# Eight of fifteen key and query transfers issued by ScalarE's queue instead of SyncE's, in a two-layer transformer kernel

## The chip, the cores and the metric

The kernel runs on one core of a Trainium2 chip. The metric is the device time of one execution in microseconds, the median of several runs. A core has five engines that each follow their own instruction list: TensorE (PE) multiplies matrices, VectorE (DVE), ScalarE (ACT) and GpSimd (POOL) work element by element, and SyncE (SP) mostly issues transfers. A transfer (DMA) is issued by an instruction on an engine's queue and then carried out by 16 DMA engines. The engines meet only at semaphores.

## The reference

The input is `x` of 32 sequences, 256 tokens each, 128 features. Two layers follow, each an attention block and a mixture-of-experts block, both with a layer norm ahead and a residual around them:

```
x = x + _L0_attn_ref(_layernorm(x), ...)   # 16 heads of 8 features, causal mask, softmax, output projection
x = x + _L0_ffn_ref(_layernorm(x), ...)    # 8 experts, the best 2 per token, relu, hidden width 256
x = x + _L1_attn_ref(_layernorm(x), ...)   # the same attention with other weights and mask value
x = x + _L1_ffn_ref(_layernorm(x), ...)    # 8 experts, the best 2 per token, silu(x w0) * (x w1), wo
```

What concerns the change is in the attention: for each sequence, `scores = q k / sqrt(8)` for 16 heads of 256 x 256, masked, then softmax, then the product with `v`.

## The kernel before

A batch is one sequence of 256 tokens. Each layer first runs its attention over the 32 batches, then the experts over 72 granules of 256 picked rows. The attention is a software pipeline (`pipeline` calls `attention` for each step and each of 12 slots): in step i a slot may work on batch i (`b0`), i-1 (`b1`), and so on up to i-7. Every engine runs the same list of steps and slots and keeps only its own work of each slot, so the order on an engine is fixed by the program text. `after(engine, semaphore, batch, ...)` makes the engine wait until the named work on that batch is done.

Queries and keys are used in two halves, a rounded one and the remainder, so that TensorE's fast float format keeps its accuracy. For a batch b0, ScalarE writes the high halves in slot 5 (line 783, `halves`, semaphore `a_qk_hi_ok`), VectorE the low halves (line 1282, `a_qk_lo_ok`). From these, transfers within the on-chip memory build two stacks: `q_stack` (three copies of 32 partitions) and `kz`, in which the keys of every head lie in their own eight rows, with zeros elsewhere. `kz` takes twelve transfers, for `part` 0, 1 and 2 and for four head slots `c`; parts 0 and 1 read the high half, part 2 the low half. `q_stack` takes three. All fifteen add to one semaphore per ring place (`stacks_in`, three places), and the count of fifteen is what `stacks_done` waits for. In the kernel before, SyncE issues all fifteen: eight of `kz` (line 474), three of `q_stack` (line 430), four of `kz` (line 474). It may start when the high halves are there and when TensorE has done the last transposed scores of the batch that had the ring place before (`a_st_ps`, all twelve units, done in slot 8). The stack of b0 is first read in slot 6 of the next step.

The scores are computed twice. From slot 6 of the next step to slot 5 of the one after, TensorE computes them with a query in each row, for the row maximum (lines 907 and 909, twelve units), and VectorE reduces them (line 1231, `neg_max`). From slot 9 of step i+2 to slot 8 of step i+3, TensorE computes them transposed (line 936, units u = 0 to 11, into two alternating banks) and ScalarE takes the exponential (line 736, `probs`). Unit u of line 936 has to wait until ScalarE has done unit u-2, since the bank is the same. GpSimd applies the causal mask (line 643), TensorE multiplies with `v` (line 950). In slot 10 ScalarE copies a transposed row block for the router (line 803, `rt`), and in slot 11 TensorE multiplies it with the gate (line 1031), which waits for that copy (`r_rt_ok`). That is there for b5, that is from step 5 of a layer on.

Of the kernel before, what the change touches and what calls it, by code (L numbers as in the profile page):

```python
# [148 lines left out]
def build(nc, w, x_dram, out_dram):  # L149
    BATCHES = x_dram.shape[0]  # L150
    with ExitStack() as ctx:
# [179 lines left out]
        kz_zero, causal_ok, no_floor = sem("kz_zero"), sem("causal_ok"), sem("no_floor")  # L331
        b_v_wide, b_v_ps, b_out_ok = sem("b_v_wide"), sem("b_v_ps"), sem("b_out_ok")
        dve_chain, pool_chain = sem("dve_chain"), sem("pool_chain")
        pool_passed, dve_passed, sp_passed = sem("pool_passed"), sem("dve_passed"), sem("sp_passed")
        stored = sem("stored")
        block = ctx.enter_context(nc.Block())

# [14 lines left out]
        def after_norms(eng, s, first, second, layer):  # L352

            done = layer * (BATCHES + LAG) + 1
            if first.exists:
                eng.wait_ge(s, first.number + done)
            elif second.exists:
                eng.wait_ge(s, second.number + LAG + done)
            else:
                eng.wait_ge(s, first.number + done)  # L360

        def tiles(b):
            return X[:, bass.ds(b.number * TILES, TILES), :]
# [31 lines left out]
        def _(sp):  # L395
# [37 lines left out]
            for layer in range(2):  # L433
                base = layer * BATCHES

                def step(at, slot):
                    b = at(0)
                    if layer and b.exists:
                        if b.least == 0:
                            early_rows_written(0)  # L440
                        if b.least == RING:
                            sp.wait_ge(F["raw_ok"], GRANULES)
                            load_up(raw_up, w["up"][1][0], up_in)
                            sp.wait_ge(F["y_ps"], GRANULES)
                            load_down(1)
                            for r in range(RING):
                                sp.wait_ge(written[r], 32 * (GRANULES // RING))
                        after(sp, combined, at(1), 1, 1, 0)
                        sp.sem_inc(sp_passed)
                        if b.least == 0:  # L450
                            sp.wait_ge(table_ok, 1)
                        for s in range(PICKS):
                            sp.dma_start(y_back[:, s, :, :], back_view[s][:, bass.ds(b.number * TILES, TILES), :]).then_inc(y_in, 16)
                    b = at(layer)
                    at_ring = at(RING + layer)
                    if b.exists:
                        after(sp, S["qk_hi_ok"], b, 1, 1, base)
                        after(sp, S["st_ps"], at_ring, UNITS, UNITS, base)
                        if layer == 0 and b.least < RING:
                            sp.wait_ge(kz_zero, b.least + 1)  # L460

                        if layer and b.least == 1:
                            sp.wait_ge(F["up_ps"], GRANULES)
                        for part in (0, 1, 2):
                            if part == 2:
                                sp_queries(b, 0)
                                sp_queries(b, 2)
                                after(sp, S["qk_lo_ok"], b, 1, 1, base)
                                sp_queries(b, 1)
                            for c in range(SLOTS):  # L470

                                row = 32 * part + HD * c
                                dst = kz[row:row + HD, b.ring, :, :].rearrange("p (g c) t -> p g c t", c=SLOTS)[:, :, c, :]
                                sp.dma_start(dst.bitcast(F32), halves[32 * c:32 * c + 32, b.ring, 1 + 2 * (part == 2), :].bitcast(F32))\  # L474
                                  .then_inc(stacks_in[b.ring], 16)
                        if layer == 0 and b.least <= len(X_PARTS):
                            load_later(b.least)
                pipeline(sp, BATCHES, 4 + layer, 1, step)

                sp.wait_ge(S["pv_ok"], BATCHES * GROUPS * (layer + 1))  # L480
                if layer:
                    sp.dma_start(raw_b, w["up"][1][1].rearrange("e d h -> d e h")).then_inc(up2_in, 16)
                sp.wait_ge(table_ok, 2 * layer + 1)
                for r in range(RING):
                    sp.wait_ge(rows_sent[r], 64 * (TURNS[r] * layer + (EARLY - r + RING - 1) // RING))

                def granule(at, slot):
                    b = at(0)
                    if b.exists:
                        back = at(UNROLL)  # L490
                        if layer == 0 and b.least == 4:
                            sp.wait_ge(up_split, EXPERTS)
                            sp.dma_start(b_down, w["b2"].rearrange("e d -> (e d)").partition_broadcast(P)).then_inc(b_in, 16)
                        if b.least == FILL_AT + 4:
                            for r in range(RING):
                                sp.wait_ge(rows_sent[r], 64 * TURNS[r] * (layer + 1))
                            sp.wait_ge(filled, 16 * (1 + EXPERTS * (layer + 1)))
                            sp.wait_ge(table_ok, 2 * layer + 2)
                        if back.exists:
                            sp.wait_ge(written[back.ring], (granule_turn(back, layer) + 1) * 32)  # L500
                            sp.sem_inc(sp_passed)
                            after(sp, F["t_ps"], back, 1, 1, layer * GRANULES)
                            sp.sem_inc(sp_passed)
                        base_row = sp.value_load(tables[0:1, 0, bass.ds(b.number, 1)], min_val=0, max_val=SPILL)
                        sp.dma_start(xs[:, b.six, :, :], rows_dram[bass.ds(base_row, GRANULE), :].rearrange("(p t) c -> p t c", t=TILES)).then_inc(xs_in[b.six], 16)
                        if b.least in range(FILL_AT, FILL_AT + 4):
                            if b.least == FILL_AT:
                                sp.wait_ge(spare_ok, layer + 1)
                                if layer == 0:
                                    sp.dma_start(rows_dram[SPILL:SPILL + GRANULE, :].rearrange("(p t) c -> p t c", t=TILES), spare[:, :, :]).then_inc(filled, 16)  # L510
                                sp.wait_ge(starts_ok, layer + 1)
                            for k in (2 * (b.least - FILL_AT), 2 * (b.least - FILL_AT) + 1):
                                at_row = sp.value_load(starts[0:1, k:k + 1], min_val=0, max_val=SPILL)
                                sp.dma_start(rows_dram[bass.ds(at_row, GRANULE), :].rearrange("(p t) c -> p t c", t=TILES), spare[:, :, :]).then_inc(filled, 16)
                pipeline(sp, GRANULES, UNROLL, 1, granule, unroll=UNROLL, static=LAST_STATIC + 1)
# [188 lines left out]
        def _(act):  # L704
# [13 lines left out]
            def parts(layer):  # L718
                base = layer * BATCHES

                def attention(at, slot, ahead=None):
# [54 lines left out]
                    if slot == 5 and b0.exists:  # L776

                        if b0.least == 0:
                            act.wait_ge(w_attn[layer], 64)
                        after(act, S["qk_ps"], b0, 1, 1, base)  # L780
                        stacks_done(act, at(RING), layer)
                        for t in range(2):
                            ins = nc.scalar.activation(halves[:, b0.ring, t, :], ps[:, BA, t * SEQ:(t + 1) * SEQ], ACT.Identity, bias=b_qk[:, layer, t:t + 1])  # L783
                        ins.then_inc(S["qk_hi_ok"], 1)
                        if layer == 0 and b0.least < RING - 1:
                            key_ones(b0.least + 1)
                    if slot == 7 and b2.exists:

                        after(act, S["mt_ps"], b2, 1, 1, base)
                        after(act, S["s_ps"], b2, UNITS, UNITS, base)  # L790
                        nc.scalar.activation(q_stack[96:P, b2.ring, :, :], ps[96:P, BA, 0:SEQ].unsqueeze(1).broadcast_to([32, GROUPS, SEQ]), ACT.Copy)\
                          .then_inc(S["m_rep"], 1)
                        if layer == 0:

                            after(act, S["cu_ok"], at(2 + RING), 1, 1, base)
                            nc.scalar.activation(c_fill[:, b2.ring, :, :], neg_m[:, b2.ring, :, :, 0], ACT.Exp, bias=fill_bias[:, :], scale=SCALE)\
                              .then_inc(S["c_ok"], 1)
# [742 lines left out]
```

## Time and profile before

| | |
|---|---|
| median of 3 runs | 1605.52 us (1604.54 to 1605.86) |
| the profiled execution's own time | 1601.98 us |
| its span | 1600.2 us |
| PE matmul busy | 1484.1 us, 93% |
| VectorE busy | 1215.7 us, 76% |
| ScalarE busy | 1066.5 us, 67% |
| GpSimd busy | 1144.5 us, 72% |
| transfers `kz<-halves`, line 474 | 768, 32.0 KB each |
| transfers `q_stack<-halves`, line 430 | 192, 128.0 KB each |

The span is the profiled execution from its first to its last recorded instruction; the own time is what the same execution took as the runs are timed. Busy time counts no instruction that issues a transfer or waits on a semaphore, so a queue that only issues shows as idle. The two attention stages are roughly 15 to 565 us and 805 to 1340 us; between them and after them lie the experts.

### The profile page before, as it was taken

The page shows a single profiled execution, that of the slowest core. Times are in us where ns is not written, and L with a number is a line of the kernel's source. Part 1 is how long each engine was busy: PE and PEld are TensorE (multiplying, and loading weights), DVE is VectorE, ACT ScalarE, POOL GpSimd, SP SyncE. Part 2 cuts the span into 40 slices and gives each one's busy share as a digit, 9 for nine tenths or more (in the row PEclk, how much of TensorE's full clock was granted, in tenths as well). Part 3 has the DMA queues.
Part 4 walks back from the last instruction along what each step waited for, and adds up shares of the span by engine and source line. Part 5 has one row for each costly group of instructions (what it writes and reads, how often), then busy time and mean ns, then how long its engine had stood idle before and what let it go on. Part 6 is the DMA issues. An engine that isn't in the chain of part 4 may idle for free.

```text
span 1600.2 us, 47207 instructions
## 1 busy us (share of the span) xinstructions
PE 1484.1 (93%) x12808; PEld 1210.0 (76%) x12809; DVE 1215.7 (76%) x3770; ACT 1066.5 (67%) x2440; POOL 1144.5 (72%) x1652
## 2 busy tenths in 40 slices
PE   3999999999999968999769999999999996999993
PEld 2788878878888757888647777777777774888883
DVE  4788888888888866555447988888888886755556
ACT  4677777777777745666527777777777776555551
POOL 5457777777777757777635788888888876766663
PEclk9999999999999979999969999999999997999997
DMA  3432212222122123333142223222222213243247
GB/s 82 125 110 61 73 58 65 65 61 69 58 70 58 39 82 106 113 102 97 50 117 65 80 81 88 79 86 79 86 79 86 79 56 91 76 120 92 88 154 243
DMA packets 128764, 138.60 MB, mean 87 GB/s; under 512 B 23614, under 2 KB 115660, under 8 KB 128656
## 3 DMA queue, kind: packets, MB, share of 16 engines
q1 hardware_dynamic: 111248, 103.43, 22.9%
q0 software_dynamic: 17408, 33.87, 6.5%
q8 instruction: 52, 0.85, 0.2%
q14 instruction: 56, 0.46, 0.1%
HBM read 46.58 MB, written 42.37 MB: 56 GB/s over the span
## 4 chain that ended last, share of the span: by engine, by line
PE 55%; issue 13%; DVE 10%; POOL 9%; ACT 6%; SPq 4%; DMA 3%; DVEq 1%; POOLq 0%; ACTq 0%
PE ps L936 9%; PE ps L950 8%; PE ps L909 7%; POOL back_dram L688 6%; PE ps L907 5%; DVE neg_max L1231 4%; PE ps L1072 4%; PE ps L1095 4%; SPq L474 3%; PE ps L1000 2%; PE ps L1083 2%; PE ps L984 2%; PE ps L972 2%; PE ps L961 1%; PE ps L1013 1%
## 5 line engine op out<-in xcount | busy, mean ns | idle before, releaser
L736 ACT ACTIVATE probs<-ps 128x512 f32<-128x512 f32 x768 | 454.8, 604 | 140.4 <-PE ps L936 129.6
L1231 DVE TENSOR_REDUCE neg_max<-ps 128x4 f32<-128x512 f32 x768 | 505.3, 682 | 18.0 <-PE ps L909 14.4
L643 POOL TENSOR_SCALAR_AFFINE_SELECT probs<-probs 128x512 f32<-128x512 f32 x512 | 319.5, 639 | 148.7 <-ACT probs L736 142.4
L909 PE MATMUL ps<-kz,q_stack 96*128 96x512 f32 x768 | 425.6, 558 | 0.0
L688 POOL DMA_INDIRECT back_dram<-probs x288 | 283.7, 985 | 129.1 <-issue 107.3
L936 PEld LDWEIGHTS ps<-q_stack,kz 128*128 128x128 f32 x2048 | 334.0, 192 | 55.5 <-ACT probs L736 11.5
L936 PE MATMUL ps<-q_stack,kz 128*128 128x256 f32 (+1 forms) x2048 | 359.0, 278 | 3.1 <-ACT probs L736 1.6
L635 POOL DMA_INDIRECT rows_dram<-x_row,row_at x256 | 261.7, 1022 | 52.7 <-issue 47.8
L950 PE MATMUL ps<-probs,v_pad 128*32 128x256 f32 (+1 forms) x4096 | 219.9, 332 | 5.7 <-POOL probs L643 5.6
L907 PE MATMUL ps<-mask_b,ident_b 128*128 128x512 bf16 x512 | 203.2, 397 | 6.8 <-DMA kz<-halves 5.8
L1095 PE MATMUL ps<-w_down,probs 128*128 x1152 | 163.3, 286 | 23.5 <-ACT probs L832 20.7
L1095 PEld LDWEIGHTS ps<-w_down,probs 128*128 128x128 f32 x1152 | 143.3, 196 | 39.3 <-issue 38.6
L950 PEld LDWEIGHTS ps<-probs,v_pad 128*32 128x32 f32 x4096 | 106.9, 109 | 68.1 <-POOL probs L643 6.4
L909 PEld LDWEIGHTS ps<-kz,q_stack 96*128 96x128 f32 x768 | 154.3, 201 | 1.0 <-DVE neg_max L1231 0.3
L600 POOL TENSOR_TENSOR rstd<-var_eps,minus_half 128x4 f32<-128x4 f32 x74 | 76.9, 1039 | 66.9 <-DVE var_eps L1174 66.2
L1072 PE MATMUL ps<-kz,halves 128*128 x432 | 118.9, 411 | 3.3 <-issue 1.8
L822 ACT ACTIVATE halves<-ps 128x256 fp32r<-128x256 f32 x144 | 55.3, 384 | 96.4 <-PE ps L1104 96.4
L832 ACT ACTIVATE probs<-ps,probs 128x128 f32<-128x128 f32 x288 | 89.9, 366 | 26.2 <-DVE ps L1469 13.8
L1282 DVE SCALAR_TENSOR_TENSOR halves<-ps,b_qk,halves 128x256 fp32r<-128x256 f32 x128 | 56.1, 480 | 62.6 <-ACT halves L783 60.9
L743 ACT ACTIVATE xn<-X,x_shift,rstd 128x128 f32 (+1 forms) x128 | 56.2, 486 | 67.7 <-POOL x_shift L605 67.4
L1477 DVE COPY probs<-ps 128x512 f32<-128x512 f32 x72 | 49.8, 691 | 63.4 <-PE ps L1083 63.4
L1072 PEld LDWEIGHTS ps<-kz,halves 128*128 128x128 f32 x432 | 76.5, 190 | 17.9 <-issue 5.1
(204 smaller groups left out, 2807.7 us busy)
## 6 DMA issues: line engine op xcount, KB each, us to landing
kz<-halves SPq DMA_DIRECT2D x768, 32.0 KB
q_stack<-halves SPq DMA_DIRECT2D x192, 128.0 KB
probs<-rows_dram SPq DMA_DIRECT2D x144, 130.0 KB
y_back<-back_dram SPq DMA_DIRECT2D x64, 128.0 KB, 2.1
back_dram<-probs POOLq DMA_INDIRECT x288
rows_dram<-x_row,row_at POOLq DMA_INDIRECT x256
kz<-back_dram SPq DMA_DIRECT2D x8, 512.0 KB, 6.6
out<-X SPq DMA_DIRECT2D x8, 512.0 KB, 3.2
```

The lines of the kernel that those rows point to most:

```text
L635: nc.gpsimd.indirect_dma_start(out=rows_dram, out_offset=bass.IndirectOffsetOnAxis(ap=row_at[:, b.ring, s, t:t + 1], axis=0), in_=x_row[:, ...
L643: nc.gpsimd.affine_select(out=view, in_=view, compare_op=ALU.is_ge, fill=0.0, base=0, pattern=[[0, SLOTS], [1, P]], channel_multiplier=-1) ...
L688: nc.gpsimd.indirect_dma_start(out=back_dram, out_offset=bass.IndirectOffsetOnAxis(ap=xs[:, b.six, t, D + 1:D + 2].bitcast(U32), axis=0), ...
L736: nc.scalar.activation(dst, ps[:, BT[u % 2], :].rearrange("p (c q) -> p c q", q=SEQ if kind < 2 else P), ACT.Exp, scale=SCALE)\
L832: ins = nc.scalar.activation(y_row[:, b5.ring, t, :], ps[:, BY[layer], t * D:(t + 1) * D], ACT.Copy, scale=xs[:, b5.six, t, D:D + 1])
L907: nc.tensor.matmul(bank.rearrange("p (c k) -> p c k", c=SLOTS), ident_b[:, :], mask_b[:, :].unsqueeze(1).broadcast_to([P, SLOTS, P]), star ...
L909: nc.tensor.matmul(bank, q_stack[0:96, b.ring, g, qt * P:(qt + 1) * P], kz[0:96, b.ring, g * SLOTS:(g + 1) * SLOTS, kt * P:(kt + 1) * P], ...
L936: ins = nc.tensor.matmul(ps[:, BT[u % 2], j * n:(j + 1) * n], kz[:, b.ring, g * SLOTS + c, kt * P:(kt + 1) * P], q_stack[:, b.ring, g, kt ...
L950: ins = nc.tensor.matmul(ps[32 * c:32 * c + 32, BO, col + kt * P:col + SEQ], v_pad[:, b3.ring, kt, lo:lo + 32], probs[:, g, c, 0:SEQ] if k ...
L1072: ins = nc.tensor.matmul(ps[:, BW[b2.pair][t], :], rows, both_ups(part)[:, bass.ds(off, 2 * HID)], start=(j == 0), stop=(j == 2), skip_gro ...
L1095: ins = nc.tensor.matmul(ps[:, BY[layer], t * D:(t + 1) * D], h_t[:, b4.pair, ch * SEQ + t * P:ch * SEQ + (t + 1) * P], d_flat[:, bass.ds( ...
L1231: nc.vector.tensor_reduce(neg_max[:, b.ring, (0, 1, 1)[kind], (0, 0, 1)[kind], g * SLOTS:(g + 1) * SLOTS], ps[:, BS[u % 3], :].rearrange(" ...
```

## The change

The eight transfers that read the keys' high halves (parts 0 and 1) leave SyncE and are issued by ScalarE in slot 9, behind that slot's exponential. The other seven stay with SyncE: the three of `q_stack` first, then the four of the keys' low half. The waits that stood ahead of the transfers (high halves written, ring place free, `kz` zeroed at first use) stand on both queues. Nothing is computed otherwise, and the number of transfers, their sizes and their semaphore are the same.

```diff
@@ sync, step @@
-                            for c in range(SLOTS):
-
-                                row = 32 * part + HD * c
-                                dst = kz[row:row + HD, b.ring, :, :].rearrange("p (g c) t -> p g c t", c=SLOTS)[:, :, c, :]
-                                sp.dma_start(dst.bitcast(F32), halves[32 * c:32 * c + 32, b.ring, 1 + 2 * (part == 2), :].bitcast(F32))\
-                                  .then_inc(stacks_in[b.ring], 16)
+                            if part == 2:
+                                for c in range(SLOTS):
+                                    send_keys(sp, b, part, c)
@@ scalar, attention @@
+                    if slot == 9 and b0.exists:
+
+                        after(act, S["qk_hi_ok"], b0, 1, 1, base)
+                        after(act, S["st_ps"], at(RING), UNITS, UNITS, base)
+                        act.sem_inc(act_passed)
+                        if layer == 0 and b0.least < RING:
+                            act.wait_ge(kz_zero, b0.least + 1)
+                        for part in range(2):
+                            for c in range(SLOTS):
+                                send_keys(act, b0, part, c)
```

`send_keys(eng, b, part, c)` is the removed body with the engine as an argument.

On ScalarE, in layer 0, in a step in which all stages are filled. Before, the exponential of slot 9 (the one with `a_pv_ok`) is followed at once by that of slot 10, the copy `rt` and the exponential of slot 11:

```order
93 L736 ACTIVATE probs<-ps 128x2x256 [waits a_pv_ok,a_st_ps]
94 L736 ACTIVATE probs<-ps 128x2x256 [waits a_st_ps]
95 L803 ACTIVATE rt<-ps 128x256 [waits r_t_ps]
96 L736 ACTIVATE probs<-ps 128x4x128 [waits a_st_ps]
97 L736 ACTIVATE probs<-ps 128x2x256 [waits a_pv_ok,a_st_ps]
```

Of the changed kernel, the same place (lines from here on are numbered higher by 3, and `send_keys` is line 366):

```order
104 L739 ACTIVATE probs<-ps 128x2x256 [waits a_pv_ok,a_st_ps]
105 L366 DMA kz<-halves 8x4x256 [waits a_qk_hi_ok,a_st_ps]
106 L366 DMA kz<-halves 8x4x256 x7
107 L739 ACTIVATE probs<-ps 128x2x256 [waits a_st_ps]
108 L816 ACTIVATE rt<-ps 128x256 [waits r_t_ps]
109 L739 ACTIVATE probs<-ps 128x4x128 [waits a_st_ps]
```

Eight issues now stand between the exponential of slot 9 and everything that ScalarE does later.

On SyncE, one step of layer 0's loop, before:

```order
49 L474 DMA kz<-halves 8x4x256 [waits a_st_ps]
50 L474 DMA kz<-halves 8x4x256 x7
51 L430 DMA q_stack<-halves 32x4x256 x2
52 L430 DMA q_stack<-halves 32x4x256 [waits a_qk_lo_ok]
53 L474 DMA kz<-halves 8x4x256 x4
```

and in the changed kernel:

```order
44 L436 DMA q_stack<-halves 32x4x256 [waits a_st_ps]
45 L436 DMA q_stack<-halves 32x4x256
46 L436 DMA q_stack<-halves 32x4x256 [waits a_qk_lo_ok]
47 L366 DMA kz<-halves 8x4x256 x4
```

Fifteen issues in a row have become seven.

## Rows read from the trace of the kernel before

**Rows 1.** Windows: us, busy of each engine, clock, DMA share, GB/s

```profile
130.00:540.00 410.00, 408.93 (x3926) 330.33 (x3925) 357.31 (x1234) 316.11 (x693) 312.60 (x495) 1.00 0.22 64
880.00:1340.00 460.00, 453.36 (x4366) 356.24 (x4364) 403.43 (x1406) 352.48 (x773) 376.80 (x590) 1.00 0.26 77
```

**Rows 2.** Chain of waits, 100 to 330 us, shares by line

```profile
by line: PE ps L936 21.3%; PE ps L950 19.2%; PE ps L909 17.1%; PE ps L907 11.9%; PE ps L1013 4.6%; PE ps L1000 4.3%; PE ps L984 3.6%; PE ps L961 3.3%; PE ps L1031 3.3%; PE ps L972 2.7%; PE ps L918 2.3%; PE ps L966 2.2%; PE ps L883 2.1%; PE 
```

**Rows 3.** Issue instructions by line: duration ns min/median/max

```profile
L474 SPq DMA_DIRECT2D kz<-halves x768: 659/672/1837, 17.5 to 1303.2; - x192
L430 SPq DMA_DIRECT2D q_stack<-halves x192: 593/595/803, 23.4 to 1300.3; - x192
L453 SPq DMA_DIRECT2D y_back<-back_dram x64: 327/342/3955, 766.9 to 1273.0; - x64
```

**Rows 4.** SyncE's timeline, two steps of layer 1: start, duration, what

```profile
1037.42 5.70 SPq L474 DMA_DIRECT2D kz<-halves  x8
...
1053.65 5.72 SPq L474 DMA_DIRECT2D kz<-halves  x8
```

**Rows 5.** ScalarE's timeline, slots 8 to 0 of a layer 1 step

```profile
1038.16 0.60 ACT L736 ACTIVATE probs<-ps 128x512 f32<-128x512 f32 x1
1039.10 1.21 ACT L736 ACTIVATE probs<-ps 128x512 f32<-128x512 f32 x2 [0.34 <-PE ps L936]
1040.20 0.38 ACT L803 ACTIVATE rt<-ps 128x256 f32<-128x256 f32 x1
1040.68 0.60 ACT L736 ACTIVATE probs<-ps 128x512 f32<-128x512 f32 x1
1042.82 0.60 ACT L736 ACTIVATE probs<-ps 128x512 f32<-128x512 f32 x1 [1.55 <-PE ps L936]
```

**Rows 6.** TensorE's timeline, the same step

```profile
1038.58 0.41 PE L936 MATMUL ps<-q_stack,kz 128*128 128x256 f32 x2
...
1040.57 0.86 PE L950 MATMUL ps<-probs,v_pad 128*32 128x256 f32 x16
1041.36 0.61 PE L1031 MATMUL ps<-gate_raw,rt 128*128 128x8 f32 x4
...
1042.28 0.40 PE L936 MATMUL ps<-q_stack,kz 128*128 128x256 f32 x2
```

**Rows 7.** Timeline of ScalarE and TensorE, a step of layer 0

```profile
306.56 1.79 ACT L736 ACTIVATE probs<-ps 128x512 f32<-128x512 f32 x3
...
306.62 0.41 PE L936 MATMUL ps<-q_stack,kz 128*128 128x256 f32 x2
...
309.40 0.61 PE L1031 MATMUL ps<-gate_raw,rt 128*128 128x8 f32 x4
```

**Rows 8.** Windows of TensorE: us, busy, granted clock, DMA share, GB/s

```profile
598.00:600.00 2.00, 2.00 (x15) 0.66 0.22 68
600.00:602.00 2.00, 2.00 (x11) 0.50 0.20 66
602.00:604.00 2.00, 2.00 (x18) 0.98 0.10 33
...
786.00:788.00 2.00, 0.84 (x4) 0.60 0.00 0
788.00:790.00 2.00, 2.00 (x11) 0.50 0.08 25
790.00:792.00 2.00, 1.79 (x9) 0.50 0.08 25
792.00:794.00 2.00, 1.77 (x11) 0.70 0.01 4
```

**Rows 9.** TensorE's timeline ahead of those windows, [idle before <- releaser]

```profile
597.70 1.22 PE L1095 MATMUL ps<-w_down,probs 128*128 x8 [2.84 <-ACT probs L832]
...
787.16 2.07 PE L1095 MATMUL ps<-w_down,probs 128*128 x8 [5.44 <-ACT probs L832]
```

**Rows 10.** Idle time of TensorE before line 907, by releaser

```profile
  DMA kz<-halves: 13.4, 12
```

**Rows 11.** Timeline of the first steps

```profile
17.51 3.61 ACT L710 ACTIVATE kz<-one_rows 32x4096 fp32r<-32x4096 f32 x1
21.24 0.88 ACT L743 ACTIVATE xn<-X,x_shift,rstd 128x128 f32<-128x128 f32 x2
...
30.00 0.61 PE L907 MATMUL ps<-mask_b,ident_b 128*128 128x512 bf16 x1 [4.23 <-DMA kz<-halves]
```

More of the change, by code:

```diff
@@ L333, in build @@
         dve_chain, pool_chain = sem("dve_chain"), sem("pool_chain")
-        pool_passed, dve_passed, sp_passed = sem("pool_passed"), sem("dve_passed"), sem("sp_passed")
+        pool_passed, dve_passed, sp_passed, act_passed = sem("pool_passed"), sem("dve_passed"), sem("sp_passed"), sem("act_passed")
         stored = sem("stored")
@@ L360, in after_norms, with send_keys @@
                 eng.wait_ge(s, first.number + done)
+        def send_keys(eng, b, part, c):
+            row = 32 * part + HD * c
+            dst = kz[row:row + HD, b.ring, :, :].rearrange("p (g c) t -> p g c t", c=SLOTS)[:, :, c, :]
+            eng.dma_start(dst.bitcast(F32), halves[32 * c:32 * c + 32, b.ring, 1 + 2 * (part == 2), :].bitcast(F32)).then_inc(stacks_in[b.ring], 16)
         def tiles(b):
```

## The prediction, made before the changed kernel ran

> **What bounds the kernel now.** I read the windows first, then the chain of waits, then the queue of issues, and last the timelines of one step. In the steady stretch of either layer TensorE is busy 408.93 of 410 us and 453.36 of 460 us, at the full granted clock of 2.4 GHz; ScalarE is busy 316.11 and 352.48, that is 77% [rows 1]. The chain of waits in layer 0 is made of TensorE lines only [rows 2]. So the attention is bound by TensorE in its fixed order, and whatever makes TensorE stand still is paid in full. SyncE's queue is not in that chain. It issues fifteen transfers in a step, 12 x 0.672 + 3 x 0.595 = 9.8 us of issuing [rows 3], in a step of 16.2 us (1053.65 - 1037.42) [rows 4]. TensorE waited for `kz<-halves` ahead of line 907 for only 13.4 us in 12 places of the whole program [rows 10]. That is the most that sooner stacks can give back directly, and it lies in the first steps of the layers.
>
> **What the change adds.** Eight issues on ScalarE's queue in each of 64 steps. An issue is not booked as busy time, but it holds the queue that issues it: SyncE needed 5.70 us for the eight, 0.71 us from one to the next [rows 4]. The trace has no issue on ScalarE. I bound it by the nearest rows: 0.342 us, the cheapest issue on SyncE (line 453), from below, and from above twice the 0.71 us, for two queues that disturb each other. I take 0.71 us, since the instruction is the same one, of the same shape and size. Length in bytes does not set it: the 128 KB issue of line 430 takes 0.595 us, the 32 KB one of line 474 takes 0.672 us [rows 3]. So ScalarE's later work is held for 5.7 us in each step.
>
> ScalarE's sum alone does not forbid it: 0.77 x 16.2 = 12.4 us of work and 5.7 us of issues make 18.1 us, 0.6 us of which can lie beside the exponential that is still running when the first issue starts. That is already 17.5 us in a step of 16.2, so a loss of 1.3 us a step is the least, even if the work could be shifted freely. It cannot, as the order shows.
>
> **Where the hold lands.** Take the step of layer 1. The exponential of slot 9 starts at 1039.10, when TensorE's unit 0 (1038.58 + 0.41 = 1038.99) is there [rows 5, 6]. ScalarE's queue then goes on to the issues; their waits are met, since the exponential of slot 8 (1038.16) has already waited for the same `a_st_ps`. The issues run from about 1039.2 to 1044.9. Behind them stand the exponential of slot 10, which ran at 1039.7 before, then `rt` (1040.20), then the exponential of slot 11 (1040.68). After: the exponential from 1045.0 to 1045.6, `rt` until 1046.0. TensorE in the meantime does everything up to the product with `v` (1040.57 + 0.86 = 1041.43) and then stands at line 1031, which needs `rt` and ran at 1041.36 [rows 6]. It can go on at about 1046.0: 4.6 us late. The unit behind it, line 936 at 1042.28, needs the exponential of slot 10 (1045.6), so it adds nothing. ScalarE's idle 1.55 us ahead of 1042.82 [rows 5] is no cover, since it comes behind line 1031. VectorE and GpSimd wait for TensorE and ScalarE at that place and cover nothing either. Layer 0 gives the same: unit 0 is done at 307.03, issues until 312.9, `rt` done at 313.9, line 1031 at 309.40 before: 4.5 us [rows 7]. I use 4.6.
>
> **The clock.** A hold of 4.6 us is long enough to lose the granted clock for a while. After a gap of 2.84 us (line 1095 at 597.70 [rows 9]) the clock was at 1.2 GHz for 3.4 us: 0.66, 0.50, 0.98 in the three windows give 1.36 + 2.00 + 0.08 us [rows 8]. After a gap of 5.44 us (787.16 [rows 9]) it was low for 1.6 + 2 + 2 + 1.2 = 6.8 us, about 6.0 of them behind the gap [rows 8]. At half the clock half of the time is lost: 1.7 us from the first pair, 3.0 us from the second, nothing if the clock should hold. My gap lies between the two, and I take 1.9 us, near the first, since the step behind the hold is as dense as that stretch (TensorE busy 2.00 of 2.00).
>
> **What is given back.** In layer 0 nothing, as TensorE is the whole chain [rows 2]. In layer 1 TensorE leaves (460 - 453.36) / 460 = 1.4% of a step idle, 0.2 us, and I allow 0.5 us a step for waits hidden in its busy time, times 27. SyncE's fifteen issues become seven, 3 x 0.595 + 4 x 0.672 = 4.5 us [rows 3], which end sooner; ScalarE's eight end at 1044.9, sooner than all fifteen did (1037.42 + 10.7 us of issuing). So no stack is late. In the first steps this pays: the first stack had TensorE wait 4.23 us [rows 11]. But there ScalarE's issues also push its own `xn` from 21.24 to about 23.2 [rows 11]. I set a gain of 10 us for the first steps of both layers (at most the 13.4 us of rows 10 and what follows from them), against a hold in steps 2 to 4, where line 1031 is not yet there and unit 3 waits alone (3.2 us from 1042.28 to 1045.5, six steps, 19 us, of which part lies beside waits of the filling pipeline). I write +4 for both together.
>
> **Sum.** Line 1031 exists for b5, so steps 5 to 31 of each layer pay, 54 steps: 54 x (4.6 + 1.9) = 351; less 27 x 0.5 = 13; plus 4: 342 us. The profiled execution took 1602.0 us, which gives 1944; the median of the runs shown is 3.5 us higher, which gives 1947. I say 1945 us, with 1870 to 2020 as this case's own range (clock loss 0.5 to 3.2 us a step).
>
> **A rule of the Trainium skill.** The page "Perfetto Trace Analysis", section "DMA Instruction — HWDGE (DVE, Sync)", says that the sequencer locks a shared generator for exclusive use, and is free for its next instruction only when the descriptors are made. The section "DMA Optimizations" of the same page advises to balance issues over several engines where the making of descriptors is the bottleneck. The first sentence speaks for the hold, the advice for a gain, which would need an engine with room behind the issue; the 9.8 us of 16.2 on SyncE say that issuing is no bottleneck here.
>
> **Rivals.**
> (a) The two queues disturb each other. SyncE's seven start when unit 11 is done, at 1037.4, and ScalarE's at 1039.2, so about 3 us of both overlap. If each issue had to wait for one of the other queue, the eight would take 5.7 + 2.9 us, and the hold would be 7.5 us: 54 x 2.9 = 157 us more, 2100 us. For it: single issues of line 474 took up to 1.837 us [rows 3]. Against it: the issue time does not follow the size, so most of it is the queue's own. The Trainium skill ("DMA: Bandwidth & Descriptors", section "Issuing engines are not separate DMA queues") has all issuers end on the same 16 DMA engines; with a DMA share of 0.22 to 0.26 [rows 1] that alone costs little.
> (b) The hold comes but the clock stays. 54 x 4.6 - 13 + 4 = 239: 1843 us. Against it are both gaps of rows 9.
> (c) An issue is cheaper on ScalarE, 0.342 us as line 453 (2.8 us for eight). The hold is then 4.6 - 2.9 = 1.7 us; 54 x 1.7 - 13 = 79 without the clock, 1684 us, and up to 1775 with it.
> (d) The other side: an issue on ScalarE holds hardly anything, the exponentials run on, and only the sooner stacks are left. TensorE saves the 13.4 us of rows 10: 1592 us. The point from which it decides is an issue of about 0.15 us: eight are then 1.2 us, the hold at line 1031 is nothing, as 1040.6 (`rt` done) lies 0.8 us ahead of 1041.36, and so about that much is free. For it speaks only that the trace has no issue on ScalarE.
>
> **How the numbers follow.** Forecast 52%, (a) 12%, (b) 16%, (c) 11%, (d) 9%. The likeliest case gives 1945 us. The range from 1790 to 2080 takes in the forecast and (b), leaves out (d), nearly all of (c) and most of (a), some 2 to 3 in 10 by the cases; I lower the foot to 1770 for the upper end of (c), which leaves 2 in 10 out. A change of 0.2% (3 us) is about what can be told from none. Faster comes from (d) alone, 8%, same 1%, slower 91%.
>
> **What would show it.** In the changed trace: ScalarE's queue with eight issues of `kz<-halves` of about 0.7 us each, ending some 5.7 us behind the exponential of slot 9; TensorE idle 4 to 5 us ahead of line 1031 (by its new number) in 54 steps, released by `rt`; ScalarE's busy time unchanged near 1066 us in a longer span; the clock at half for 3 to 4 us behind each hold; steps of about 22 us. Issues of 1.0 us or more where SyncE issues too would show (a), a clock of 1.00 in the steady windows (b). The forecast is wrong in its base if line 1031 is released on time, since then issues do not hold ScalarE.

## The result and the profile after

The changed kernel takes 2026.36 us (median of 4 runs, 2022.97 to 2030.41) against 1605.69 us before. The ratio is 1.262, with a 95% interval of 1.261 to 1.264: 421 us slower. The forecast was 1945 us with a range of 1770 to 2080, so the way and the main mechanism were right and the size was 81 us short. The profiled execution took 2030.41 us, its span is 2028.6 us.

The page of the changed kernel, busy time and share of the span, then the clock in 40 slices:

```profile
PE 1643.0 (81%) x12808; PEld 1339.6 (66%) x12809; DVE 1251.7 (62%) x3770; ACT 1054.0 (52%) x2440; POOL 1145.7 (56%) x1652
...
PEclk9888888888888887999958888888888888989998
...
PE 53%; ACTq 17%; issue 12%; POOL 7%; ACT 5%; DVE 3%; DMA 1%; POOLq 0%; DVEq 0%; SPq 0%
ACTq L366 17%; PE ps L949 10%; PE ps L922 8%; PE ps L963 7%; PE ps L920 6%; POOL back_dram L691 6%; PE ps L1044 3%; PE ps L1085 3%; PE ps L1013 2%; PE ps L1026 2%; PE ps L1108 2%; PE ps L997 2%; PE ps L974 2%; PE ps L985 2%; ACT probs L739 1%
```

ScalarE does the same 2440 instructions in nearly the same time (1066.5 us before, 1054.0 now), in a longer span. What is new is in the third line, which is the chain of waits by engine: ScalarE's queue (ACTq), that is its issues at line 366, holds 17% of the chain. No ScalarE issue stood there before. The clock, full in the steady windows before [rows 1], shows 8 in nearly every slice of both attention stages.

The issues themselves, by queue, in nanoseconds min/median/max, of the changed kernel:

```profile
L366 ACTq DMA_DIRECT2D kz<-halves x512: 681/682/1650, 17.6 to 1719.0; - x171
L366 SPq DMA_DIRECT2D kz<-halves x256: 660/710/1310, 19.5 to 1716.4; - x128
```

An issue costs 0.682 us on ScalarE, against 0.672 us on SyncE before [rows 3]; SyncE's own, beside ScalarE's, now take 0.710 us. One step of layer 0, in ScalarE's, its queue's and SyncE's timeline, with TensorE's gate product (line 1044, before 1031):

```profile
300.77 1.20 ACT L739 ACTIVATE probs<-ps 128x512 f32<-128x512 f32 x2
301.50 5.69 ACTq L366 DMA_DIRECT2D kz<-halves  x8
...
301.61 2.95 SPq L366 DMA_DIRECT2D kz<-halves  x4
302.83 0.86 PE L963 MATMUL ps<-probs,v_pad 128*32 128x256 f32 x16
307.31 0.60 ACT L739 ACTIVATE probs<-ps 128x512 f32<-128x512 f32 x1 [5.34 <-issue]
307.80 0.38 ACT L816 ACTIVATE rt<-ps 128x256 f32<-128x256 f32 x1
308.06 0.60 ACT L739 ACTIVATE probs<-ps 128x512 f32<-128x512 f32 x1
...
308.23 1.02 PE L1044 MATMUL ps<-gate_raw,rt 128*128 128x8 f32 x4 [4.54 <-ACT rt L816]
```

This is [rows 7] with the eight issues in it. The first one starts at 301.50, while the exponentials of 300.77 run on until 301.97. Then ScalarE is empty for 5.34 us, the next exponential and `rt` follow, and TensorE stands for 4.54 us ahead of the gate product. Such a gap is in all 54 steps that have a gate product and issues; the changed kernel's waits sum to

```profile
PE ps L1044 <- ACT rt L816: 247.6, 55, 5.0
```

(us in total, times, longest). The clock in that step, in windows of 1 us of TensorE (us, busy, granted clock, DMA share, GB/s):

```profile
306.00:307.00 1.00, 0.00 (x0) 1.00 0.15 44
307.00:308.00 1.00, 0.00 (x0) 0.69 0.19 65
308.00:309.00 1.00, 0.77 (x4) 0.50 0.01 1
...
313.00:314.00 1.00, 1.00 (x5) 0.50 0.21 67
314.00:315.00 1.00, 1.00 (x19) 0.90 0.00 0
```

It falls to 1.2 GHz inside the gap, at about 307.4, and is back at 2.4 GHz at about 314.2: 6.8 us, of which 6.0 lie behind the gap. That is the length seen after the longer of the two gaps of [rows 8, 9], not after the shorter. It is 6.8 us in 52 of the 54 steps, and 3.4 us in the other two.

Where the 428.4 us between the two profiled executions (2030.4 - 1602.0) lie follows from the starts of the gate product (64 in each trace):

| stretch | before | after | more |
|---|---|---|---|
| to the first gate product of layer 0 (step 5) | 94.6 | 119.3 | 24.7 |
| layer 0, 26 steps | 429.6, 16.52 each | 619.0, 23.81 each | 189.4 |
| rest of layer 0's emptying | 68.9 | 71.7 | 2.8 |
| experts and first five steps of layer 1 | 289.4 | 312.5 | 23.1 |
| layer 1, 26 steps | 414.7, 15.95 each | 598.2, 23.01 each | 183.4 |
| emptying of layer 1, last experts, end | | | 5.0 |

The first gate product of each layer is itself held 4.5 us, so some 388 us belong to the 54 steps, 7.2 us each, about 39 us to the filling steps, and about 2 us to the experts and the end.

### The profile page after: what moved, and what is told of

Read it like the earlier page. It is cut to its first block, busy times and chain, and to the rows that moved or that the text cites. A ratio compares the mean times of both kernels' runs of the same rounds, so it can differ in the third digit from the quotient of the medians.

```text
span 2028.6 us, 47271 instructions
## 1 busy us (share of the span) xinstructions
PE 1643.0 (81%) x12808; PEld 1339.6 (66%) x12809; DVE 1251.7 (62%) x3770; ACT 1054.0 (52%) x2440; POOL 1145.7 (56%) x1652
## 4 chain that ended last, share of the span: by engine, by line
PE 53%; ACTq 17%; issue 12%; POOL 7%; ACT 5%; DVE 3%; DMA 1%; POOLq 0%; DVEq 0%; SPq 0%
ACTq L366 17%; PE ps L949 10%; PE ps L922 8%; PE ps L963 7%; PE ps L920 6%; POOL back_dram L691 6%; PE ps L1044 3%; PE ps L1085 3%; PE ps L1013 2%; PE ps L1026 2%; PE ps L1108 2%; PE ps L997 2%; PE ps L974 2%; PE ps L985 2%; ACT probs L739 1%
## 5 line engine op out<-in xcount | busy, mean ns | idle before, releaser
L922 PE MATMUL ps<-kz,q_stack 96*128 96x512 f32 x768 | 487.1, 637 | 0.0
L949 PEld LDWEIGHTS ps<-q_stack,kz 128*128 128x128 f32 x2048 | 393.7, 222 | 94.2 <-ACT probs L739 33.3
L949 PE MATMUL ps<-q_stack,kz 128*128 128x256 f32 (+1 forms) x2048 | 401.8, 304 | 29.2 <-ACT probs L739 27.5
L1044 PE MATMUL ps<-gate_raw,rt 128*128 128x8 f32 x256 | 61.6, 351 | 247.6 <-ACT rt L816 247.6
L963 PE MATMUL ps<-probs,v_pad 128*32 128x256 f32 (+1 forms) x4096 | 233.6, 348 | 3.6 <-POOL probs L646 3.5
L920 PE MATMUL ps<-mask_b,ident_b 128*128 128x512 bf16 x512 | 229.5, 448 | 1.6 <-DVE neg_max L1244 1.3
L1044 PEld LDWEIGHTS ps<-gate_raw,rt 128*128 128x128 f32 x256 | 55.7, 304 | 263.4 <-ACT rt L816 257.4
L922 PEld LDWEIGHTS ps<-kz,q_stack 96*128 96x128 f32 x768 | 177.2, 231 | 1.6 <-DVE neg_max L1244 1.1
L963 PEld LDWEIGHTS ps<-probs,v_pad 128*32 128x32 f32 x4096 | 111.0, 114 | 73.9 <-issue 10.7
L759 ACT ACTIVATE v_pad<-ps 128x128 f32<-128x128 f32 x128 | 29.0, 283 | 141.2 <-PE ps L997 141.2
L603 POOL TENSOR_TENSOR rstd<-var_eps,minus_half 128x4 f32<-128x4 f32 x74 | 76.9, 1039 | 24.8 <-DVE var_eps L1187 24.7
```

Of the source, the lines that this page charges most:

```text
L920: nc.tensor.matmul(bank.rearrange("p (c k) -> p c k", c=SLOTS), ident_b[:, :], mask_b[:, :].unsqueeze(1).broadcast_to([P, SLOTS, P]), star ...
L922: nc.tensor.matmul(bank, q_stack[0:96, b.ring, g, qt * P:(qt + 1) * P], kz[0:96, b.ring, g * SLOTS:(g + 1) * SLOTS, kt * P:(kt + 1) * P], ...
L949: ins = nc.tensor.matmul(ps[:, BT[u % 2], j * n:(j + 1) * n], kz[:, b.ring, g * SLOTS + c, kt * P:(kt + 1) * P], q_stack[:, b.ring, g, kt ...
L963: ins = nc.tensor.matmul(ps[32 * c:32 * c + 32, BO, col + kt * P:col + SEQ], v_pad[:, b3.ring, kt, lo:lo + 32], probs[:, g, c, 0:SEQ] if k ...
```

## The experiments

**Without the issues.** Is it the issues, or the new waits and the new order?

```diff
 scalar, slot 9: waits and semaphore instruction stay
-                        for part in range(2):
-                            for c in range(SLOTS):
-                                send_keys(act, b0, part, c)
 sync: behind the three of q_stack
-                                for c in range(SLOTS):
-                                    send_keys(sp, b, part, c)
+                                for n in range(3 * SLOTS):
+                                    send_keys(sp, b, n // SLOTS, n % SLOTS)
```

> No transfer is issued by ScalarE; SyncE issues all fifteen, the queries' three first and then the twelve of the keys. ScalarE keeps the two waits and the semaphore instruction of slot 9. Theory (the issues hold ScalarE's queue): as before, 1603 to 1609 us, and no idle time ahead of the gate product. Rival (the new waits, or the new order on SyncE, carry a part of the 421 us): more than 10 us slower than before.

Measured: 1607.15 us, ratio 1.001 (1.000 to 1.0019). The new order and the waits cost 3 us at most. The 421 us come with the issues.

**One, two and four issues.** The first 1, 2 or 4 of the eight are issued by ScalarE, the others by SyncE ahead of the queries, as before:

```diff
-                        for part in range(2):
-                            for c in range(SLOTS):
-                                send_keys(act, b0, part, c)
+                        for n in range(4):
+                            send_keys(act, b0, n // SLOTS, n % SLOTS)
```

> One of the eight issues on ScalarE, seven with SyncE. Theory: one issue holds 0.72 us, and the copy for the router had 0.8 us of room ahead of the gate product, so nothing is held: 1598 to 1610 us, with at most some us gained in the first steps. Rival (every issue on ScalarE costs its time in full, or an eighth of the 421 us): 1645 to 1660 us.

> Two of the eight issues on ScalarE in every step. Theory (hold = 0.72 us times the number of issues, less 1.2 us of room, from the 1.70 us that four issues held and the 4.54 us of eight): 0.2 us a step, too short for the clock: 54 x 0.2 = 13 us over the kernel with one issue, 1612 to 1618 us. Rival (the cost grows with the number from the second issue on, as from four to eight): more than 1640 us.

> Four of the eight issues on ScalarE. Theory: hold 4 x 0.72 less the 1.15 us of room = 1.7 us ahead of the gate product, in 54 steps 92 us, so 1700 us if the clock stays, and up to 1790 us if a gap of 1.7 us lowers it as one of 1.9 us did in the experts' stage. Rival (cost in proportion to the number): 1605 + 421/2 = 1816 us.

| issues | time, us | ratio (95%) | gap ahead of the gate product | step, layer 0 / 1 |
|---|---|---|---|---|
| 0 (before) | 1605.7 | | none | 16.52 / 15.95 |
| 1 | 1602.5 | 0.998 (0.997 to 0.999) | none | 16.55 / 15.98 |
| 2 | 1618.1 | 1.008 (1.006 to 1.009) | 0.3 us | 16.84 / 16.21 |
| 4 | 1751.7 | 1.090 (1.088 to 1.092) | 1.70 us | 19.31 / 18.70 |
| 8 | 2026.4 | 1.262 (1.261 to 1.264) | 4.54 us | 23.81 / 23.01 |

The gap is the waiting time by the profile: with two issues 12.9 us in 47 waits. In a step of layer 0 with two issues:

```profile
259.54 1.41 ACTq L366 DMA_DIRECT2D kz<-halves  x2
...
262.00 0.61 PE L1043 MATMUL ps<-gate_raw,rt 128*128 128x8 f32 x4 [0.26 <-ACT rt L815]
```

In the trace with four issues, ScalarE's queue and TensorE in a step of layer 0:

```profile
287.56 2.85 ACTq L366 DMA_DIRECT2D kz<-halves  x4
...
291.46 0.61 PE L1043 MATMUL ps<-gate_raw,rt 128*128 128x8 f32 x4 [1.70 <-ACT rt L815]
```

The gap is 0.71 us times the number less about 1.2 us of room: 1.7 us for four and 4.5 us for eight as calculated. So one issue is free and the second begins to cost. The steps grow by more than the gap as soon as the gap is long enough for the clock. With four issues the step is 2.8 us longer for 1.70 us of gap. Some gaps lower the clock, some do not. Behind the one that ends at 291.46 it stays full, behind the next, of 1.69 us and ending at 309.68, it falls (windows of TensorE: us, busy, granted clock, DMA share, GB/s):

```profile
294.00:298.00 4.00, 4.00 (x41) 1.00 0.17 33
...
310.00:314.00 4.00, 4.00 (x18) 0.58 0.52 63
```

In 17 steps of layer 0 it falls, for 3.4 us each; these steps take 19.9 us, and the ones in which it stays take 18.2 us. The difference of 1.7 us is half of 3.4 us, and 18.2 us is the step before plus the gap. So the same gap shows both costs apart. Why one gap lowers the clock and the next of equal length does not is not shown.

This rejects a cost in proportion (1816 us for four); 1751.7 us lies inside the theory's 1700 to 1790.

**The clock by itself.** Nineteen multiplications that nobody reads fill the gap on TensorE, in a bank that is free there:

```diff
+                        if b0.exists and b6.exists:
+                            after(pe, R["place_ok"], b6, 1, 1, base)
+                            for n in range(19):
+                                nc.tensor.matmul(ps[:, BA, :].rearrange("p (c k) -> p c k", c=SLOTS), ident_b[:, :],
+                                                 mask_b[:, :].unsqueeze(1).broadcast_to([P, SLOTS, P]), start=True, stop=True, skip_group_check=True)
                         after(pe, R["rt_ok"], b5, 1, 1, base)   # the wait of the gate product
```

> The changed kernel with 19 multiplications of 512 columns whose result nobody reads, on TensorE ahead of its wait for the router's copy (steps 6 to 31 of each layer, 52 in all): some 4.1 us of work inside the hold of 4.5 us. Theory (hold 4.5 us a step, the remaining 2.4 to 2.8 us a step lost by the clock): the clock stays at 1.00, steps of 21.0 us in layer 0 and 20.5 us in layer 1, 2026 - 136 = 1890 us. Rival (the remainder is not the clock, but slower supply from ScalarE and its queue behind the hold): the clock stays at 1.00 and the steps stay near 23.8 us, 2020 us or more.

Measured: 1894.44 us, ratio 1.180 (1.178 to 1.182). TensorE's timeline, and the windows of all engines in layer 0 (the clock is the number behind the last bracket):

```profile
306.48 4.27 PE L1045 MATMUL ps<-mask_b,ident_b 128*128 128x512 bf16 x19
311.11 0.61 PE L1049 MATMUL ps<-gate_raw,rt 128*128 128x8 f32 x4 [0.36 <-ACT rt L816]
...
130.00:700.00 570.00, 557.40 (x4774) 406.47 (x4773) 405.07 (x1348) 339.89 (x751) 340.22 (x535) 1.00 0.20 49
```

The same window measure of the changed kernel gave 0.86 (130 to 780 us):

```profile
130.00:780.00 650.00, 528.38 (x4382) 430.27 (x4381) 416.52 (x1383) 347.06 (x770) 348.12 (x550) 0.86 0.18 43
```

With more work, the kernel is 132 us faster than the changed one. The gate product is as late as in the changed kernel, the clock stays at 1.00, and the steps fall from 23.81 to 21.31 us and from 23.01 to 20.78 us. These means take in step 5, whose gap is not filled. Without it they fall from 23.86 to 21.23 us and from 23.04 to 20.65 us. So the clock alone costs 2.6 us a step in layer 0 and 2.4 us in layer 1, and what is left, 4.7 us a step, is the hold, with at most 0.2 us of something else. The rival, slower supply from ScalarE, is out.

**The eight issues behind the router's copy.** The block of slot 9 is moved to slot 10, behind the copy `rt` (line 816 of the changed kernel, 806 of this one):

```diff
+                    if slot == 10 and b0.exists:      # behind rt
-                    if slot == 9 and b0.exists:
```

> The eight issues in a row, but in slot 10 behind the router's copy instead of slot 9. Theory: the gate product runs on time; TensorE now stands at the transposed scores of unit 4, which need the exponential of slot 11: issues from 1040.3 to 1046.0, exponential to 1046.7, against 1042.8 before: a hold of 3.9 us, the clock is lost as before: 2026 - 54 x 0.6 = 1993 us. Rival (only the gate product is sensitive, the exponentials have room): under 1750 us.

Measured: 1921.84 us, ratio 1.197 (1.195 to 1.199). TensorE no longer waits at the gate product but at line 949, where unit 4 needs the exponential behind the issues: 2.7 us in layer 0 and 3.5 us in layer 1:

```profile
304.53 5.00 ACTq L366 DMA_DIRECT2D kz<-halves  x7
...
310.29 0.80 PE L949 MATMUL ps<-q_stack,kz 128*128 128x256 f32 x2 [2.72 <-ACT probs L739]
...
1291.90 0.51 PE L949 MATMUL ps<-q_stack,kz 128*128 128x256 f32 x2 [3.50 <-ACT probs L739]
```

The expected 3.9 us came from layer 1 alone; in layer 0 TensorE has line 1013 of the old numbering ahead of it, which is done before it stands. So the cost does follow the place, and the gate product was not the only point that is sensitive. The expectation of 1993 us missed by 71 us. Some 43 us of that is the hold, which I took from layer 1 for both, and too long even there (3.1 us in the mean of both layers). Most of the rest is the clock: the steps are 21.43 and 21.67 us, 4.9 and 5.7 us longer than before, which leaves 2.2 us beside the hold where the expectation had kept 2.7 us.

**The eight issues one by one.** All eight stay on ScalarE:

```diff
+SPREAD = {9: (0,), 10: (1,), 11: (2, 3), 0: (4, 5), 1: (6,), 2: (7,)}
+                    late = b0 if slot >= 9 else b1
+                    if slot in SPREAD and late.exists:
+                        for n in SPREAD[slot]:
+                            send_keys(act, late, n // SLOTS, n % SLOTS)
```

> All eight issues stay on ScalarE, but one by one: one behind the exponentials of slots 9, 10, 1 and 2, two behind those of slots 11 and 0. Theory (an issue takes the queue only, beside the activation that is already running; in a row of eight only the first has such cover): a lone issue of 0.72 us behind an exponential of 0.60 us adds 0.1 us, the pairs lie where ScalarE was idle for 1.5 and 1.3 us; 1600 to 1625 us, clock at 1.00. Rival (an issue takes ScalarE's time as work does, 12.4 + 5.7 us in a step of 16.2 us): 1.3 to 1.9 us a step, 1680 to 1710 us. Second rival (eight issues cost the same wherever they stand): near 2026 us.

Measured: 1646.09 us, ratio 1.026 (1.024 to 1.027). The steps are 17.25 and 16.66 us, 0.7 us longer than before, with the clock at 1.00. ScalarE and its queue in a step of layer 0:

```profile
306.79 0.60 ACT L740 ACTIVATE probs<-ps 128x512 f32<-128x512 f32 x1 [0.34 <-PE ps L951]
306.81 0.68 ACTq L367 DMA_DIRECT2D kz<-halves  x1
307.60 0.38 ACT L818 ACTIVATE rt<-ps 128x256 f32<-128x256 f32 x1 [0.21 <-issue]
307.71 0.68 ACTq L367 DMA_DIRECT2D kz<-halves  x1
307.88 0.59 ACT L740 ACTIVATE probs<-ps 128x512 f32<-128x512 f32 x1
```

The issue of 306.81 lies beside the exponential of 306.79 nearly whole and leaves 0.21 us of idle time. The same eight issues that cost 421 us in a row cost 40 us apart. That is between my two theories and nearer to the first: ScalarE's 12.4 us of work and 5.7 us of issues would not fit into 16.66 us (layer 1) if they could not overlap.

The 0.7 us a step that stay are not lost at the gate product. Two issues stand ahead of `rt` here too, but each behind an exponential of its own, and TensorE does not wait there, while two in a row cost 0.3 us. Counted from the gate product, TensorE's step runs as before for 6.2 us; in the 1.5 us behind that it falls back by 0.65 us, at the transposed scores (line 951) and the product with `v` (line 965). There its releasers, the exponentials, stand behind the issues of slots 1 and 2:

```profile
313.53 0.68 ACTq L367 DMA_DIRECT2D kz<-halves  x1
...
314.33 0.60 ACT L740 ACTIVATE probs<-ps 128x512 f32<-128x512 f32 x1 [0.35 <-PE ps L951]
314.35 0.68 ACTq L367 DMA_DIRECT2D kz<-halves  x1
...
314.98 0.50 PE L951 MATMUL ps<-q_stack,kz 128*128 128x256 f32 x2 [0.20 <-ACT probs L740]
315.22 0.60 ACT L740 ACTIVATE probs<-ps 128x512 f32<-128x512 f32 x1 [0.29 <-issue]
```

The first of these issues runs when ScalarE has little under way and ends at 314.21, just ahead of the exponential of 314.33; the second outlasts that exponential. That these two carry the 0.65 us is read from the order in the trace, and no run leaves them out alone.

**The filling steps.** As the changed kernel, but batches 0 to 3 of each layer as before:

```diff
+        def on_act(b):
+            return 8 if b.least >= 4 else 0
```

ScalarE issues the first `on_act(b)` of the eight, and SyncE the others.

> As the changed kernel, but the batches 0 to 3 of each layer are issued as before, all by SyncE. Theory (of the 48 us that the two filling stages lost, the largest part is two holds a layer in steps 2 and 3 with their clock, some 6 us each, and the push of the first xn): 1985 to 1995 us. Rival (the filling stages lose by something else, the other order on SyncE or the step 4 alone): 2010 us or more.

Measured: 2009.74 us, 16.6 us faster than the changed kernel by the medians (24 us between the two profiled executions), not 31 to 41. That is at the edge of the rival (2010 us or more), and one of the causes that it names, step 4, has a part. The first gate product comes at 106.6 us (94.6 before, 119.3 in the changed kernel). The 12 us that remain are two holds with their clock, the one of step 4, which I had not taken out (batch 4 is still ScalarE's), and the gate product's own. The expectation forgot the latter. TensorE's timeline has them as

```profile
83.88 0.80 PE L952 MATMUL ps<-q_stack,kz 128*128 128x256 f32 x2 [4.45 <-ACT probs L743]
...
106.61 1.00 PE L1047 MATMUL ps<-gate_raw,rt 128*128 128x8 f32 x4 [4.80 <-ACT rt L819]
```

The remaining difference, 12.7 us in layer 0, goes with two holds of the changed kernel (of 4.9 and 4.7 us) and their clock, less what the sooner stacks give.

**Only where it pays.** Four of the eight for batches 0 and 1, where TensorE waits for stacks and ScalarE has little to do:

```diff
+        def on_act(b):
+            return 4 if b.least < 2 else 1
```

> Four of the eight issues on ScalarE for batches 0 and 1 of each layer, one for all others. Theory: the first stack of layer 0 is complete 2.2 us sooner than with one issue (TensorE waited 3.7 us for it there), hidden beside the 3.6 us activation that ScalarE runs then; 1594 to 1602 us. Rival (the first steps are bound by the chain of norms, not by the stacks): 1602 us as with one issue.

> Four of the eight issues on ScalarE for batches 0 and 1 of each layer, one for all others, timed again in more rounds. Theory: 1597 to 1601 us, clear of the kernel before. Rival (the earlier difference was chance): within 2 us of the kernel before.

And the same with none in the other steps (`else 0`):

> Four of the eight issues on ScalarE for batches 0 and 1 of each layer, none for the others. Theory (what is gained lies in the first steps, where TensorE waits for the first stacks): as with one issue in the other steps, 1597 to 1601 us. Rival (the single issue per step carries the gain): 1603 us or more.

Measured: 1599.13 us (ratio 0.9962, 0.9948 to 0.9976) and, again, 1596.85 us (0.9950, 0.9937 to 0.9964) with one issue in the other steps; 1600.84 us (0.9973, 0.9963 to 0.9982) with none. All are faster than the kernel before, by some 5 to 9 us. The first steps of the former, against [rows 11]:

```profile
17.51 3.18 SPq L370 DMA_DIRECT2D kz<-halves  x4
17.59 3.65 ACTq L370 DMA_DIRECT2D kz<-halves  x4
...
27.87 0.61 PE L923 MATMUL ps<-mask_b,ident_b 128*128 128x512 bf16 x1 [1.99 <-DMA kz<-halves]
```

The first stack is awaited 1.99 us instead of 4.23, and the scores start 2.1 us sooner. ScalarE's four issues lie beside an activation of 3.6 us. They take 3.65 us here, against 2.85 us in the trace with four issues above, and SyncE's four take 3.18 us against 2.89 us.

The one issue in the other steps adds something: timed side by side, the kernel with it took 1595.94 to 1598.17 us in five runs, the one without it 1599.23 to 1602.47 us in nine. The first timing of the former, 1599.13 us, is only 1.7 us less than the 1600.84 us of the latter, so how much it adds is open, and so is where, since its steps are as long as before (16.52 and 15.96 us).

## Why the prediction was right, and where it was short

- **An issue holds ScalarE's queue.** Right. 0.682 us by the median against 0.672 on SyncE, 5.69 us for eight against 5.70 [rows 4].
- **The place of the hold.** Right. The gate product, released by `rt`, 4.54 us in layer 0 and 4.4 to 5.0 us in layer 1, 4.6 expected from [rows 5 to 7].
- **The clock.** The mechanism was right, the term was mis-sized: 1.9 us a step taken, 2.6 and 2.4 us measured by the filled gap. I took the value near the shorter gap of [rows 9]; the low stretch was 6.8 us, as behind the longer one. With the halfway value of my own two rows, 2.35 us, the term would have been short by little.
- **What is given back.** 0.5 us a step in layer 1 was taken; the step grew 7.05 us there and 7.28 us in layer 0, so 0.2 us at most. These three lines together, 388 us against 351 - 13 = 338, explain 50 us of the miss.
- **The filling steps.** This term failed: +4 us taken, 39 us measured. I set the holds of steps 2 to 4 at 3.2 us without clock and mostly beside other waits. They were 4.9, 4.7 and 3.8 us, in the open, at line 949, and each took the clock with it. The trace of the changed kernel has them in layer 0 as

```profile
52.58 0.80 PE L949 MATMUL ps<-q_stack,kz 128*128 128x256 f32 x2 [4.90 <-ACT probs L739]
...
75.20 0.77 PE L949 MATMUL ps<-q_stack,kz 128*128 128x256 f32 x2 [4.69 <-ACT probs L739]
...
96.51 0.80 PE L949 MATMUL ps<-q_stack,kz 128*128 128x256 f32 x2 [3.78 <-ACT probs L739]
```

  The push of the first `xn` was there too: 24.31 instead of 21.24 [rows 11], 1 us more than I said, and the first stack's gain was only 1.3 us. The 10 us of gain drew on a misread row: the 13.4 us of [rows 10] add the waits of TensorE's weight loads to those of its multiplications. The multiplications alone waited for these transfers as follows (us, times), 4.23 us of it in the first step:

```profile
  DMA kz<-halves: 5.8, 5
```

  This makes 35 us of the miss. The last 2 us lie in the experts and the end; the sum is 86 us between profiled executions, of which the medians show 81.
- **SyncE's relief gives nothing in the steady steps.** Nothing speaks against it. In the trace before, TensorE never waits for `kz<-halves` in the steady steps, and with one issue fewer on SyncE they stay at 16.55 and 15.98 us. No run relieves SyncE of all eight without giving them to ScalarE; the other order alone gives 1607.15 us.
- **Rival (a), two queues that disturb each other.** Out for the steady steps: in the step above both queues issue side by side, SyncE's four in 2.95 us (2.89 us alone, in the trace before) and ScalarE's eight in 5.69 us (SyncE's eight alone 5.70 [rows 4]). In two of the filling steps of layer 0 ScalarE's eight took 6.6 us, too rare to matter; whether the other queue is the cause there is not shown. The Trainium skill ("Perfetto Trace Analysis", section "DMA Instruction — HWDGE (DVE, Sync)") tells of one generator that is locked for the time of an issue; if it is so here, the lock is a small part of the 0.68 us. That the sequencer is free for its next instruction only at the end of an issue, as the same section has it, agrees with the 5.34 us of an empty ScalarE.
- **Rivals (b), (c), (d).** Out by the clock of 0.86, the 0.682 us and the ratio of 1.262. The room that I gave for (d), about 0.8 us, was 1.2 us: one issue of 0.7 us is free, and two in a row cost 0.3 us.
- **The sum of ScalarE's work.** This step of the argument failed: I counted 17.5 us as the least for a step of layer 1. Spread out, the eight issues fit into 16.66 us there (17.25 us in layer 0). An issue can lie beside every running activation, not only beside the first.

## What to carry to other kernels

An issue of a transfer is free on a computing engine only where that engine's queue has room of its length, so look for the next instruction behind it that somebody waits for, and count from there. Issues in a row find cover once; apart, each finds its own, so a long run of them is the costliest form. A gap on a TensorE that was never idle costs its own length and, where it is long enough, a stretch at half the clock besides; here 1.7 us was enough in some steps and not in others.

## What the runs showed of the hardware

- The same issue takes nearly the same time on both queues (0.682 and 0.672 us). Where both queues issue together in the steady steps, ScalarE's stay at 0.682 us and SyncE's take 0.710 us; in the first step four took 3.65 us on ScalarE and 3.18 us on SyncE.
- An issue runs beside the activation that ScalarE has already started, 0.68 us beside 0.60 us, with 0.21 us left over.
- A gap of 4.54 us cost 2.6 us more by the clock; one of 1.70 us took the clock in part of the steps (19.9 us a step against 18.2 us), one of 0.3 us in none (1.00 in the steady windows with two issues). Work without use in the gap, 4.27 us of it, kept the clock and made the kernel 132 us faster than with an idle TensorE.
